# Both layers in one block, layer 1's first batch prepared inside layer 0, and each head's sums turned by DMAs through memory

## The chip, the cores and the metric

The kernel runs on one core of a Trainium2 chip. The engines of a core work side by side, each on its own queue of instructions, and wait for each other by semaphores: TensorE (PE) multiplies matrices, VectorE (DVE) and ScalarE (ACT) work element by element, GpSimd (POOL) does the same and reductions across partitions, SyncE (SP) issues the DMAs. The metric is the device time of one execution in microseconds (us); smaller is better.

## What is computed

x has 8 batches of 2048 nodes with 256 features, adj is a 2048 x 2048 matrix of 0 and 1. Both layers add what they compute to their input. Layer 0 attends with 4 heads of 64, a softmax over each of 8 chunks of 256 neighbours apart; layer 1 weighs with the exponential of a sum of a source and a target term (both leaky), again with 4 heads of 64. Cut to what matters, from the reference (parts left out are marked):

```python
def _L0_gnn_ref(x, adj_matrix, Wq, bq, Wk, bk, Wv, bv, Wo, bo, gamma, beta):
    ...
    scores = jnp.einsum('bhnd,bhjcd->bhnjc', q, kc) / jnp.sqrt(jnp.asarray(Dh, dtype=q.dtype))
    scores = jnp.clip(scores, -10.0, 10.0)
    mask = adj_matrix.reshape(N, Nc, CHUNK)[None, None]
    scores = jnp.where(mask == 0, jnp.asarray(-10.0, scores.dtype), scores)
    attn = jax.nn.softmax(scores, axis=-1)
    ctx = jnp.einsum('bhnjc,bhjcd->bhnd', attn, vc)
    ctx = ctx.transpose(0, 2, 1, 3).reshape(B, N, Dout)
    out = ctx @ Wo.T + bo
    out = out + x
    ...
    out = (out - mu) * jax.lax.rsqrt(var + EPS) * gamma + beta

def _L1_gnn_ref(h, adj, W, a):
    ...
    e = e_src[:, :, None, :] + e_dst[:, None, :, :]
    e = jnp.where(e >= 0, e, ALPHA * e)
    mask = (adj > 0)[None, :, :, None]
    e = jnp.where(mask, e, NEG_INF)
    attn = jax.nn.softmax(e, axis=2)
    h_prime = jnp.einsum('bijh,bjhd->bihd', attn, q)
    return jax.nn.elu(h_prime.reshape(B, N, H * D))

# layer 0, then layer 1
h = jnp.maximum(_layernorm(x, axis=-1), 0.0)
x = x + _L0_gnn_ref(h, adj, ...)
h = jnp.maximum(_layernorm(x, axis=-1), 0.0)
x = x + _L1_gnn_ref(h, adj, L1_gnn_W, L1_gnn_a)
```

## The kernel before

Both layers are written engine by engine, with semaphores set by hand; each is a block of its own with its own SBUF and PSUM, and layer 1's engines begin when layer 0's block has ended. Between them the layers pass x1 (layer 0's result) and near (the mask, one byte an entry) through memory.

**Layer 0** (`layer0`) goes through 512 chunks: batch b (8), pair of heads pr (2), and 32 chunks c of a pair, in four quarters of eight. For each chunk TensorE makes the scores of the chunk two ahead, `total` (the sums of the softmax) and `apply` (the weighted values); VectorE clips (L562) and normalises (L575), ScalarE takes the exponential (L405), logarithm (L417) and inverse (L429), POOL adds tiles (L326) and parts (L334). Behind the chunks, a group at a time in a single PSUM bank `pj`, TensorE does what the next pair or batch needs (`behind`): the turning of h, and the projections for q, k and v; h itself is loaded, its statistics taken and its relu made in the first half of the batch before. The last batch has no batch behind it, and so leaves these out. After its last chunk come the eight context groups (`project_context`), which are added to the rest on VectorE, statistics (L523, L530), the gain and the shift (L600, L604) of the last rows, and the stores.

**Layer 1** (`layer1`) first prepares batch 0: it loads x1 and the mask, makes statistics and h, turns h, projects it (L1422, sixteen groups; each gives the 256 values of a tile and 8 sums that the weights were extended by), counts on TensorE which rows have no neighbour ("lone", L1506, L1513), sums h for the mean of all rows (L1429), takes the largest target term over all rows by a reduction across partitions on POOL (L1107), and makes r and q from it (L1166, L1157). r is turned (L1434), sent to memory (L1144, s_rows) and spread over all partitions.
Then each batch has 64 steps: head n (4) times 16 tiles jt. VectorE weighs a tile (L1291) into one of four buffers p (128x2048), and TensorE multiplies it: eight products into num (L1476) and four into den (L1480). Behind the steps TensorE has groups at fixed steps, in two PSUM banks that alternate, and each waits for the release of the group two before: the turning of the next batch's h (steps 29 to 32), its projections (two a step at 37 to 44), the mean at 46 and the turning of r at 54.
A head's end is worked off behind the next head, n: after its last step ScalarE copies the sums (den, L1174), VectorE the products (num, L1301, after weighing 3 of head n). TensorE turns them in three groups, one after each of the steps 1, 2 and 3 of head n (L1446: the sums, then two halves of the products). ScalarE takes the turned sums out (L1182), VectorE adds the lone rows, inverts and scales (L1308, L1310, L1315, `finish_sums`, after weighing 6), ScalarE takes the exponential of the negative part, VectorE ends the elu and adds x1 (L1325, L1329, after weighing 10 or 12), and SP stores. `order` is the list of all groups in a batch; `released` gives what frees a group's bank.

Of the kernel before, what the change touches and what calls it, by code (L numbers as in the profile page):

```python
# [32 lines left out]
def layer0(nc, x, adjT, wqT, bq, wkT, bk, wvT, bv, bv_cols, woT, bo, gamma, beta, near, x1):  # L33
# [33 lines left out]
    with ExitStack() as ctx_:  # L67
        def sb(name, shape, dt):
            return ctx_.enter_context(nc.sbuf_tensor(name, shape, dt))

        def sem(name):
            return ctx_.enter_context(nc.semaphore(name))

        limit = sb("a_limit", [P, NT, N], I8)
        h = sb("a_h", [P, NT, F], F32)
        xr = sb("a_xr", [P, RING, 2, F], F32)
        o = sb("a_o", [P, NT, F], F32)
        hT = sb("a_hT", [P, KT, N], F32)
        v = sb("a_v", [P, NT, F], F32)
        ctxT = sb("a_ctxT", [P, PAIRS, N], F32)  # L80
        q_st = sb("a_q_st", [P, 2, N], F16)
        kh_st = sb("a_kh_st", [P, 2, N], F16)
        kl_st = sb("a_kl_st", [P, 2, N], F16)
        k_hi, k_lo = sb("a_k_hi", [P, N], F16), sb("a_k_lo", [P, N], F16)
        q_hi, q_lo = sb("a_q_hi", [P, N], F16), sb("a_q_lo", [P, N], F16)
        e = sb("a_e", [P, SLOTS, 2, IW], F32)
        wq, wk = sb("a_wq", [P, KT, F], F32), sb("a_wk", [P, KT, F], F32)
        wv, wo = sb("a_wv", [P, KT, F], F32), sb("a_wo", [P, KT, F], F32)
        bq_c, bk_c = sb("a_bq", [P, PAIRS], F32), sb("a_bk", [P, PAIRS], F32)
        bv_r, bo_r = sb("a_bv", [P, F], F32), sb("a_bo", [P, F], F32)  # L90
        gamma_r, beta_r = sb("a_gamma", [P, F], F32), sb("a_beta", [P, F], F32)
        both = sb("a_both", [P, 2, 2, IW], F32)
        part = sb("a_part", [P, 2, IW], F32)
        eps_c = sb("a_eps", [P, 1], F32)
        ident = sb("a_ident", [P, P], F32)
        ones = sb("a_ones", [P, D], F32)
        stats = sb("a_stats", [P, NT, 6], F32)
        mv = sb("a_mv", [P, NT, 2], F32)
        rstd_x, shift_x = sb("a_rstd_x", [P, NT], F32), sb("a_shift_x", [P, NT], F32)
        rstd_r, shift_r = sb("a_rstd_r", [P, NT], F32), sb("a_shift_r", [P, NT], F32)  # L100
        rstd_o, shift_o = sb("a_rstd_o", [P, NT], F32), sb("a_shift_o", [P, NT], F32)
        sc = ctx_.enter_context(nc.psum_tensor("a_sc", [P, 4, IW], F32))
        num = ctx_.enter_context(nc.psum_tensor("a_num", [P, 2, IW], F32))
        den = ctx_.enter_context(nc.psum_tensor("a_den", [P, IW], F32))
        pj = ctx_.enter_context(nc.psum_tensor("a_pj", [P, IW], F32))

        weights_in = sem("a_weights_in")
        adj_in = [sem(f"a_adj_in{k}") for k in range(STAGES)]
        mask_built = sem("a_mask_built")
        limit_made = sem("a_limit_made")  # L110
        near_stored = [sem(f"a_near_stored{k}") for k in range(NEAR)]
        const_ready = sem("a_const_ready")
        x_begun = [sem(f"a_x_begun{k}") for k in range(X_IN)]
        last_ready = sem("a_last_ready")
        last_stored = sem("a_last_stored")
        x_in = sem("a_x_in")
        xr_in = [sem(f"a_xr_in{k}") for k in range(RING)]
        o_in = sem("a_o_in")
        beta_added = sem("a_beta_added")
        pair_done = sem("a_pair_done")  # L120
        x1_stored = sem("a_x1_stored")
        stats_made = sem("a_stats_made")
        waited = sem("a_waited")
        mv_ready = sem("a_mv_ready")
        pool_step = sem("a_pool_step")
        log_ready = sem("a_log_ready")
# [729 lines left out]

# [699 lines left out]
```

## Time and profile before

| | us |
|---|---|
| median of 3 runs | 4259.91 |
| lowest and highest | 4255.98, 4260.97 |
| the profiled execution, its own time | 4256.97 |
| its span in the profile | 4255.2 |
| TensorE busy | 4077.0 (96%) |
| VectorE busy | 3359.2 (79%) |
| ScalarE busy | 2560.8 (60%) |
| POOL busy | 1946.6 (46%) |

The span is that of the traced work; the execution's own time has a little around it. Busy time counts instructions that compute. POOL works in layer 0 only, but for one reduction a batch in layer 1. A share tells how full an engine is over the whole span, and not at which place another one is waited for; the views by stretch, the chain of waits (the chain that ended last, followed back from the end) and the timeline tell that. Layer 0's chunks take the first 2595 us, layer 1's steps the time from 2700 us on.

### The profile page before, as it was taken

The page shows a single profiled execution, that of the slowest core. Times are in us where ns is not written, and L with a number is a line of the kernel's source. Part 1 is how long each engine was busy: PE and PEld are TensorE (multiplying, and loading weights), DVE is VectorE, ACT ScalarE, POOL GpSimd, SP SyncE. Part 2 cuts the span into 40 slices and gives each one's busy share as a digit, 9 for nine tenths or more (in the row PEclk, how much of TensorE's full clock was granted, in tenths as well). Part 3 has the DMA queues.
Part 4 walks back from the last instruction along what each step waited for, and adds up shares of the span by engine and source line. Part 5 has one row for each costly group of instructions (what it writes and reads, how often), then busy time and mean ns, then how long its engine had stood idle before and what let it go on. Part 6 is the DMA issues. An engine that isn't in the chain of part 4 may idle for free. (4 is left out here: it accounts for less than half of the span.)

```text
span 4255.2 us, 110443 instructions
## 1 busy us (share of the span) xinstructions
PE 4077.0 (96%) x48140; PEld 1510.3 (35%) x48140; DVE 3359.2 (79%) x3642; ACT 2560.8 (60%) x4338; POOL 1946.6 (46%) x1109
## 2 busy tenths in 40 slices
PE   6999999999999999999999995899999999999998
PEld 2334334334334334334334332333333333333332
DVE  7776776776776776776776775689898989989898
ACT  6886886886887887887887886332323232222310
POOL 1787787787787787787787794000000000000000
PEclk9999999999999999999999998899999999999999
DMA  7012022022022022022022022202122121202021
GB/s 282 19 34 59 23 62 59 22 64 59 22 63 59 22 64 59 22 63 59 22 63 59 21 63 83 71 21 86 51 55 68 33 82 30 81 21 81 21 66 25
DMA packets 261506, 235.76 MB, mean 55 GB/s; under 512 B 141856, under 2 KB 230304, under 8 KB 254880
## 3 DMA queue, kind: packets, MB, share of 16 engines
q1 hardware_dynamic: 261024, 228.70, 18.6%
q8 instruction: 380, 6.23, 0.6%
q14 instruction: 102, 0.84, 0.1%
HBM read 140.31 MB, written 38.01 MB: 42 GB/s over the span
## 5 line engine op out<-in xcount | busy, mean ns | idle before, releaser
L326 POOL TENSOR_TENSOR a_both<-a_e 128x1024 f32<-128x1024 f32 x512 | 1222.5, 2388 | 649.6 <-PE a_den L795 482.6
L1291 DVE SCALAR_TENSOR_TENSOR b_p<-b_r,b_q,b_mask 128x2048 f32<-128x2048 f32 x512 | 1184.4, 2345 | 132.8 <-PE b_den L1480 123.0
L405 ACT ACTIVATE a_e<-a_e 128x1024 f32<-128x1024 f32 x1024 | 1056.7, 1055 | 279.2 <-DVE a_e L562 265.2
L562 DVE SCALAR_TENSOR_TENSOR a_e<-a_sc,a_limit 128x1024 f32<-128x1024 f32 x1024 | 1201.5, 1215 | 22.9 <-PE a_sc L726 21.9
L785 PE MATMUL a_num<-a_e,a_v 128*32 128x512 f32 x8192 | 973.1, 593 | 28.3 <-DVE a_part L575 20.9
L1476 PE MATMUL b_num<-b_p,b_u 128*32 128x512 f32 x8192 | 978.1, 595 | 17.2 <-DVE b_p L1291 17.2
L726 PE MATMUL a_sc<-a_q_st,a_kh_st 128*32 128x512 f16 x8192 | 811.4, 380 | 18.7 <-DVE a_e L562 14.0
L726 PE MATMUL a_sc<-a_q_st,a_kl_st 128*32 128x512 f16 x8192 | 809.9, 379 | 0.0
L1107 POOL PARTITION_ALL_REDUCE b_top<-b_dmax x8 | 3.0, 372 | 1377.4 <-DVE b_dmax L1280 1325.8
L575 DVE TENSOR_TENSOR a_part<-a_num,a_part 128x512 f32<-128x512 f32 x448 | 308.9, 690 | 400.9 <-ACT a_part L429 399.2
L429 ACT ACTIVATE a_part<-a_den 64x512 f32<-64x512 f32 x1024 | 605.6, 591 | 25.3 <-POOL a_ctxT L334 5.1
L334 POOL TENSOR_TENSOR a_ctxT<-a_ctxT,a_part 128x512 f32<-128x512 f32 x448 | 582.3, 1300 | 1.5 <-DVE a_part L575 1.2
L1480 PE MATMUL b_den<-b_p,b_g 128*32 128x512 f32 x4096 | 534.1, 593 | 0.0
L785 PEld LDWEIGHTS a_num<-a_e,a_v 128*32 128x32 f32 x8192 | 252.7, 110 | 562.7 <-issue 397.0
L1476 PEld LDWEIGHTS b_num<-b_p,b_u 128*32 128x32 f32 x8192 | 251.7, 110 | 551.8 <-issue 513.0
L726 PEld LDWEIGHTS a_sc<-a_q_st,a_kh_st 128*32 128x32 f16 x8192 | 231.0, 97 | 341.7 <-DVE a_e L562 116.3
L726 PEld LDWEIGHTS a_sc<-a_q_st,a_kl_st 128*32 128x32 f16 x8192 | 232.1, 97 | 254.2 <-issue 88.7
L795 PE MATMUL a_den<-a_both,a_ones 128*32 128x512 f32 x2048 | 267.4, 596 | 18.6 <-POOL a_both L326 9.9
L1174 ACT ACTIVATE b_den_s<-b_den 128x512 f32<-128x512 f32 x32 | 18.9, 592 | 403.9 <-PE b_den L1480 403.7
L417 ACT ACTIVATE a_den<-a_den 128x512 f32<-128x512 f32 x256 | 148.9, 582 | 171.5 <-PE a_den L795 169.9
L1480 PEld LDWEIGHTS b_den<-b_p,b_g 128*32 128x32 f32 x4096 | 133.4, 110 | 306.9 <-issue 306.9
L1134 ACT ACTIVATE b_hv<-b_pj 128x256 f32<-128x256 f32 x128 | 49.1, 383 | 202.4 <-PE b_pj L1422 202.4
(134 smaller groups left out, 2884.1 us busy)
## 6 DMA issues: line engine op xcount, KB each, us to landing
b_r<-s_rows SPq DMA_DIRECT2D x32, 1024.0 KB, 6.5
a_kh_st<-a_k_hi SPq DMA_DIRECT2D x128, 128.0 KB, 2.3
a_kl_st<-a_k_lo SPq DMA_DIRECT2D x128, 128.0 KB, 2.3
a_h<-x SPq DMA_DIRECT2D x8, 2048.0 KB, 9.1
a_o<-x SPq DMA_DIRECT2D x8, 2048.0 KB, 8.4
b_hv<-x SPq DMA_DIRECT2D x32, 512.0 KB, 5.8
b_xr<-x SPq DMA_DIRECT2D x32, 512.0 KB, 4.2
out<-b_xr SPq DMA_DIRECT2D x32, 512.0 KB, 3.8
```

The source lines that it names most:

```text
L326: nc.gpsimd.tensor_tensor(both[:, ch % 2, :, :], e[:, s, :, :], e[:, s + 1, :, :], ALU.add).then_inc(both_ready, 1)
L334: nc.gpsimd.tensor_tensor(columns(ch), columns(ch), part[:, ch % 2, :], ALU.add).then_inc(ctx_added, 1)
L405: nc.scalar.activation(tile, tile, ACT.Exp, scale=float(D) ** -0.5).then_inc(p_ready, 1)
L429: last = nc.scalar.activation(part[half * D:(half + 1) * D, ch % 2, :], src, ACT.Exp, scale=-1.0)
L562: nc.vector.scalar_tensor_tensor(e[:, slot(at), :, :], sc[:, 2 * (jt % 2):2 * (jt % 2) + 2, :], -EDGE, spread(limit[:, jt % NT, ib * IW:(i ...
L575: nc.vector.tensor_tensor(to, num[:, ch % 2, :], part[:, ch % 2, :], ALU.mult).then_inc(normed, 1)
L726: last = nc.tensor.matmul(out[mine, :], w[:, mine], src, start=start, stop=stop)
L785: last = nc.tensor.matmul(num[g * DH:(g + 1) * DH, ch % 2, :], v[:, jt, d0:d0 + DH], e[:, slot(JC * ch + i), hd, :], start=(i == 0), stop= ...
L795: last = nc.tensor.matmul(den[g * DH:(g + 1) * DH, :], ones[:, 0:DH], both[:, g // 2, g % 2, :], start=True, stop=True)
L1291: nc.vector.scalar_tensor_tensor(p[:, jt % PB, :], r[:, n, :], q[:, n, jt:jt + 1], mask[:, jt, :], ALU.max, ALU.mult).then_inc(p_ready, 1)
L1476: nc.tensor.matmul(num[c * DH:(c + 1) * DH, s, half, :], u[:, jt, n * D + half * DH:n * D + (half + 1) * DH], p[:, jt % PB, c * IW:(c + 1) ...
L1480: last = nc.tensor.matmul(den[c * 32:(c + 1) * 32, s, :], g32[:, jt, n, :], p[:, jt % PB, c * IW:(c + 1) * IW], start=(jt == 0), stop=end)
```

## The change

A class `Shared` holds SBUF and PSUM for both layers, which now stand in one block (`layer0` only keeps its inputs, `layer1` runs `first_layer` and `second_layer`). Tiles of layer 0 are reused under new names: the buffers p are `s_stacks`, the spread r `s_tiles`, the values u `s_v`, and num_s, den_s and y lie in `s_ctxT`; xr and neg lie in `s_o`, small tables in `s_wv` and `s_wqk`; the eight PSUM banks are `s_bank`.

In layer 0's last batch the preparation of layer 1's batch 0 stands where the other batches prepare theirs: h is read from x1 of batch 0, its statistics, relu and turning run as in the other batches, and in the second half of the batch the weights are extended on VectorE (c = 12 to 15), sixteen projection groups run in the third quarter (two a chunk, before and after `apply`), each moved by two copies on VectorE, maxima and sums follow at c = 24 and 25, the reduction on POOL at c = 26, the scales and r and q at c = 26 to 29, and the turning of r at c = 29. The mean's product follows the last chunk. What POOL adds to the last batch's rows (beta) stands after the chunks. The gain and shift of the last rows run on VectorE behind layer 1's weighings 2 to 9, the count of lone rows on TensorE after step 9 of layer 1, and the last store of x1 in batch 0 of layer 1.

At a head's end the sums go from SBUF to memory as four rows and come back by a second DMA as 128 x 16 single elements (`turn_den`); SP waits for the first before it issues the second. Their group of transposes and ScalarE's copy are gone. The two groups for the products both stand after step 3 of the next head, and VectorE scales after weighing 9 (before 6) and ends the elu after weighing 13 or 15 (before 10 or 12).

The core of the diff (most of it is the move of functions by one level, and renamed tiles; the indentation of unchanged lines is that of the changed kernel):

```diff
-                sp.dma_start(h[:], rows_of(x, b + 1 if nxt else b)).then_inc(x_in, 16)
+            sp.dma_start(h[:], rows_of(x, b + 1) if nxt else rows_of(x1, 0)).then_inc(x_in, 16)
...
+        sp.wait_ge(behind_free, j_tail + 1)
+        sp.wait_ge(s.h_summed, KT)
+        sp.dma_start(last_x, rows_of(x, B - 1)).then_inc(last_x_in, 16)
+        sp.wait_ge(s.prep_free, s.G_PREP)
+        sp.dma_start(s_dram, s.s_rows[:]).then_inc(s.s_out, 16)
...
-                if pr == 1 and b == B - 1 and 8 <= c < 8 + G_WO:
-                    add_beta_last(c - 8)
+            if pr == 1 and b == B - 1 and c == PEAK + 2:
+                pool.wait_ge(s.dmax_ready, 1)
+                pool.sem_inc(waited, 1)
+                nc.gpsimd.partition_all_reduce(s.top[:], s.dmax[:], P, RMAX).then_inc(s.top_ready, 1)
...
+        for k in range(G_WO):
+            add_beta_last(k)
...
+        def move_mean():
+            act.wait_ge(s.mean_made, 1)
+            for quarter in range(4):
+                for c in range(4):
+                    last = nc.scalar.activation(s.mean_next[c * DH:(c + 1) * DH, :, quarter],
+                                                pj[quarter * DH:(quarter + 1) * DH, 0:PAIRS], ACT.Copy, scale=1.0 / N)
+            last.then_inc(s.mean_moved, 1)
...
+        move_mean()
...
+        def move_pj(t):
+            dve.wait_ge(behind_ready, j_pj + t + 1)
+            nc.vector.tensor_copy(h[:, t, :], pj[:, 0:F])
+            nc.vector.tensor_copy(s.sd[:, t, :], pj[:, F:FX]).then_inc(behind_free, 1)
...
+            if c // NCH == PJ // NCH:
+                move_pj(2 * (c - PJ) + 1)
+            if c == PEAK:
+                dve.wait_ge(behind_free, j_tail + 1)
+                nc.vector.reduce_max(s.dmax[:], s.sd[:, :, 4:].rearrange("p t h -> p h t"),
+                                     axis=AX_X).then_inc(s.dmax_ready, 1)
+            if c in (PEAK, PEAK + 1):
+                kt = c - PEAK
+                nc.vector.reduce_sum(s.h_sum[:, kt:kt + 1], hT[:, kt, :], axis=AX_X).then_inc(s.h_summed, 1)
+            if c == SCALE:
+                dve.wait_ge(s.top_ready, 1)
+                nc.vector.tensor_scalar(s.top_g[:], s.top[:], -ALPHA, None, ALU.mult)
+                nc.vector.tensor_scalar(s.top_q[:], s.top[:], ALPHA - 1.0, None, ALU.mult).then_inc(s.tops_scaled, 1)
...
+        def last_gain(k):
+            post(B - 1, k, tail_bank(k)).then_inc(pair_done, 1)
...
+        def project_second(t):
+            if t == 0:
+                pe.wait_ge(s.wa_step, 8)
+            pe.wait_ge(behind_free, j_pj + t + 1)
+            for kt in range(KT):
+                last = by_columns(pj[:, 0:FX], hT[:, kt, t * P:(t + 1) * P], wx[:, kt, :], kt == 0, kt == KT - 1)
+            last.then_inc(behind_ready, 1)
...
+            if c == ROWS:
+                pe.wait_ge(behind_free, j_tail + 1)
+                pe.wait_ge(s.r_ready, 1)
+                pe.sem_inc(waited, 1)
+                nc.tensor.transpose(pj[0:4 * NT, 0:P], s.r_c[:].rearrange("p h t -> p (h t)"),
+                                    ident[:]).then_inc(s.prep_ready, s.G_PREP)
...
+        make_mean()
         for g in range(G_WO):
+            if g == 0:
+                pe.wait_ge(inverse_ready, CHUNKS)
+            elif g == 1:
+                pe.wait_ge(s.mean_moved, 1)
+            else:
+                pe.wait_ge(behind_free, j_tail + g)
             wait_context(B - 1, g // 2)
...
-    G_END = 3
+    G_END = 2
...
-            behind[n * NT + 1 + k].append(("end", n - 1, k))
+            behind[n * NT + 3].append(("end", n - 1, k))
...
+        def turn_den(b, n):
+            sp.wait_ge(den_copied, b * NH + n + 1)
+            sp.sem_inc(waited, 1)
+            m = b * NH + n
+            if m == 0:
+                for k in range(M_IN):
+                    sp.wait_ge(mask_in[k], 16)
+            rows = near[4 * (n % 2):4 * (n % 2) + 4, :].bitcast(F32)
+            sp.dma_start(rows, den_s[0:P:32, n % 2, :]).then_inc(den_out, 16)
+            sp.wait_ge(den_out, 16 * (m + 1))
+            sp.dma_start(sums_s[:].rearrange("p (c k) -> p c k", c=4),
+                         rows.rearrange("c (k p) -> p c k", p=P),
+                         allow_slow_non_contiguous=True).then_inc(den_in, 16)
...
-            def take_sums(b, n, bank, begin=False):
-                act.wait_ge(end_ready, (b * NH + n) * G_END + 1)
-                if not begin:
-                    act.wait_ge(y_step, b * NH + n)
-                sums = pj[:, bank, :].rearrange("p (k c z) -> p c k z", k=TK, c=4)[:, :, :, 0]
-                nc.scalar.activation(sums_s[:].rearrange("p (c k) -> p c k", c=4), sums, ACT.Copy).then_inc(sums_taken, 1)
...
-                dve.wait_ge(sums_taken, m + 1)
+            dve.wait_ge(den_in, 16 * (m + 1))
...
+                    weigh(b, n, jt)
+                    if first:
+                        end_first_layer(i)
+                        count_lone(i)
                     if not (first and n == 0):
                         bb, nn = (b, n - 1) if n else (b - 1, 3)
                         if jt == 3:
                             take_num(bb, nn)
-                            if jt == 6:
+                        if jt == 9:
                             finish_sums(bb, nn, [at[("end", n - 1, k)] for k in range(G_END)])
-                            if jt == (12 if n == 1 else 10):
+                        if jt == (15 if n == 1 else 13):
                             finish_elu(bb, nn)
                     if i == 6:
+                        if first:
+                            dve.wait_ge(s.mean_moved, 1)
+                        else:
                         dve.wait_ge(prep_free, (b + 1) * G_PREP)
-                            if not first:
...
+            if i == 1:
+                s.last_shift()
+            if 2 <= i < 2 + 8:
+                s.last_gain(i - 2)
...
-                if group[2] == 0:
-                    return sums_taken, b * NH + group[1] + 1
-                return end_free, 2 * (b * NH + group[1]) + group[2]
+            return end_free, 2 * (b * NH + group[1]) + group[2] + 1
```

The order of instructions at three places. VectorE at the border of the layers, before: the last gain and sum of layer 0, then the preparation of batch 0 (statistics, the extension of the weights, maxima and scales), then the first weighings (L1291).

```order
L604 TENSOR_TENSOR a_o<-a_sc,a_h 128x512
L67 UNCONDITIONAL_BRANCH
L1259 UNCONDITIONAL_BRANCH
L1262 BN_STATS b_stats<-b_hv 128x6 x16
L1268 BN_AGGR b_mv<-b_stats 128x2 x16
L1274 SCALAR_TENSOR_TENSOR b_shift<-b_mv,b_rstd 128x16
...
L1396 COPY b_lone_c<-b_den 128x16
L1336 COPY b_q<-b_q_next 128x64
L1291 SCALAR_TENSOR_TENSOR b_p<-b_r,b_q,b_mask 128x2048 x7
```

The same place now, from the aggregation of layer 0's last statistics on (L1488 weighs, L707 and L711 are the gain and the sum of layer 0's last rows):

```order
L637 BN_AGGR s_mv<-s_stats 128x2 x16
L1456 UNCONDITIONAL_BRANCH
L1533 COPY s_wv<-s_wv 128x64
L1488 SCALAR_TENSOR_TENSOR s_stacks<-s_tiles,s_wv,s_limit 128x2048 x2
L699 SCALAR_TENSOR_TENSOR a_shift_o<-s_mv,a_rstd_o 128x16
L1488 SCALAR_TENSOR_TENSOR s_stacks<-s_tiles,s_wv,s_limit 128x2048
L707 TENSOR_TENSOR s_bank<-s_bank,a_gamma 128x512
L711 TENSOR_TENSOR s_o<-s_bank,s_hT 128x512
L1488 SCALAR_TENSOR_TENSOR s_stacks<-s_tiles,s_wv,s_limit 128x2048
```

The weighings follow the aggregation, and the gain and sum have moved in between them. VectorE at the end of head 1, worked off in head 2, before:

```order
L1301 SCALAR_TENSOR_TENSOR b_num_s<-b_lone_b,b_mean_c,b_num 128x512 x2
L1291 SCALAR_TENSOR_TENSOR b_p<-b_r,b_q,b_mask 128x2048 x3
L1308 TENSOR_TENSOR b_den_c<-b_sums_s,b_lone_c 128x16
L1310 RECIPROCAL b_rz<-b_den_c 128x16
L1315 TENSOR_TENSOR b_y<-b_pj,b_rz 128x16x32 x2
L1291 SCALAR_TENSOR_TENSOR b_p<-b_r,b_q,b_mask 128x2048 x4
L1325 SCALAR_TENSOR_TENSOR b_y<-b_y,b_neg 128x1024
L1329 SCALAR_TENSOR_TENSOR b_xr<-b_y,b_xr 128x1024
```

and now:

```order
L1498 SCALAR_TENSOR_TENSOR s_ctxT<-s_part,s_wqk,s_bank 128x512 x2
L1488 SCALAR_TENSOR_TENSOR s_stacks<-s_tiles,s_wv,s_limit 128x2048 x6
L1505 TENSOR_TENSOR s_wqk<-s_wqk 128x16
L1507 RECIPROCAL s_wqk<-s_wqk 128x16
L1512 TENSOR_TENSOR s_ctxT<-s_bank,s_wqk 128x16x32 x2
L1488 SCALAR_TENSOR_TENSOR s_stacks<-s_tiles,s_wv,s_limit 128x2048 x4
L1522 SCALAR_TENSOR_TENSOR s_ctxT<-s_ctxT,s_o 128x1024
L1526 SCALAR_TENSOR_TENSOR s_o<-s_ctxT,s_o 128x1024
```

The scaling stands three weighings later. TensorE there, from the end of step 33 to the first projections at step 37, before (L1446 turns, L1422 projects):

```order
L1446 MATMUL b_pj<-b_ident,b_den_s 128x128 x4
L1476 MATMUL b_num<-b_p,b_u 32x512 x8
L1480 MATMUL b_den<-b_p,b_g 32x512 x4
L1446 MATMUL b_pj<-b_ident,b_num_s 128x128 x4
L1476 MATMUL b_num<-b_p,b_u 32x512 x8
L1480 MATMUL b_den<-b_p,b_g 32x512 x4
L1446 MATMUL b_pj<-b_ident,b_num_s 128x128 x4
L1476 MATMUL b_num<-b_p,b_u 32x512 x8
L1480 MATMUL b_den<-b_p,b_g 32x512 x4
L1476 MATMUL b_num<-b_p,b_u 32x512 x8
L1480 MATMUL b_den<-b_p,b_g 32x512 x4
L1422 MATMUL b_pj<-b_wx,b_hT 32x264 x16
```

and now, from the end of step 35:

```order
L1634 MATMUL s_bank<-s_ident,s_ctxT 128x128 x8
L1664 MATMUL s_bank<-s_stacks,s_v 32x512 x8
L1668 MATMUL s_bank<-s_stacks,s_halves 32x512 x4
L1664 MATMUL s_bank<-s_stacks,s_v 32x512 x8
L1668 MATMUL s_bank<-s_stacks,s_halves 32x512 x4
L1613 MATMUL s_bank<-s_wqk,s_hT 32x264 x16
```

One group of four is gone, the other two stand together, and the projections are where they were.

## Rows read from the trace of the kernel before

**Rows 1.** Windows: start:end, us, busy us and count by engine, clock, DMA, GB/s.
```profile
2595.00:2700.00 105.00, 46.03 (x661) 28.63 (x661) 37.57 (x109) 50.64 (x157) 10.24 (x13) 0.73 0.28 100
2708.00:2740.00 32.00, 32.00 (x302) 9.87 (x296) 32.00 (x24) 2.34 (x9) 0.00 (x0) 1.00 0.39 99
2890.00:2967.00 77.00, 76.38 (x700) 23.58 (x696) 75.59 (x75) 14.32 (x35) 0.00 (x0) 1.00 0.22 63
2981.40:3037.90 56.50, 56.50 (x626) 22.19 (x620) 42.47 (x26) 13.70 (x50) 0.00 (x0) 1.00 0.10 23
```

**Rows 2.** Chain of waits at the border: start, us, what.
```profile
2664.17 14.45 PE b_pj L1422 x256
2678.61 3.47 PE b_den L1506 x64
...
2683.50 5.56 issue
```

**Rows 3.** Windows of layer 0's second half: batch 6's third quarter, batch 7's last two.
```profile
2207.35:2251.10 43.75, 43.75 (x544) 15.71 (x540) 29.25 (x32) 38.02 (x55) 32.44 (x20) 1.00 0.01 2
2524.30:2560.30 36.00, 32.49 (x420) 12.54 (x416) 23.68 (x26) 32.87 (x47) 33.28 (x21) 1.00 0.01 1
2560.30:2594.70 34.40, 30.47 (x384) 11.46 (x384) 23.06 (x24) 30.00 (x42) 33.93 (x21) 1.00 0.01 2
```

**Rows 4.** Timeline at the border: start, us, engine, line, operation, out<-in, count.
```profile
2618.26 1.17 DVE L530 BATCH_NORM_AGGREGATE a_mv<-a_stats 128x2 f32<-128x6 f32 x16
...
2625.81 0.69 DVE L600 TENSOR_TENSOR a_sc<-a_sc,a_gamma 128x512 f32<-128x512 f32 x1
...
2683.09 2.81 ACT L1139 ACTIVATE b_mean_next<-b_pj 32x2 f32<-32x2 f32 x16 [3.96 <-PE b_pj L1429]
```

**Rows 5.** DMAs: queue totals; then out<-in, count, KB each, us to landing.
```profile
q1 hardware_dynamic: 261024, 228.70, 18.6%
...
b_xr<-x SPq DMA_DIRECT2D x32, 512.0 KB, 4.2
...
b_mask<-near SPq DMA_DIRECT2D x4, 1024.0 KB, 12.6
...
s_rows<-b_s_rows SPq DMA_DIRECT2D x8, 32.0 KB, 1.8
```

**Rows 6.** Windows of L562, first halves of batches 6 and 7: VectorE's busy time.
```profile
1974.38:2137.45 163.07, 75.01 (x64) 1.00 0.15 40
2294.88:2454.40 159.52, 75.12 (x65) 1.00 0.15 41
```

**Rows 7.** Timeline at the end of head 1, steps 31 to 37.
```profile
2989.98 1.04 PE L1480 MATMUL b_den<-b_p,b_g 128*32 128x512 f32 x8
...
2993.34 0.57 ACT L1174 ACTIVATE b_den_s<-b_den 128x512 f32<-128x512 f32 x1
2993.72 1.04 PE L1480 MATMUL b_den<-b_p,b_g 128*32 128x512 f32 x8
...
2997.02 1.04 PE L1480 MATMUL b_den<-b_p,b_g 128*32 128x512 f32 x8
...
2998.13 2.35 DVE L1291 SCALAR_TENSOR_TENSOR b_p<-b_r,b_q,b_mask 128x2048 f32<-128x2048 f32 x1 [0.95 <-PE b_den L1480]
...
3000.39 0.17 DVE L1308 TENSOR_TENSOR b_den_c<-b_sums_s,b_lone_c 128x16 f32<-128x16 f32 x1
...
3000.89 0.69 DVE L1315 TENSOR_TENSOR b_y<-b_pj,b_rz 128x512 f32<-128x512 f32 x1
...
3003.61 1.04 PE L1480 MATMUL b_den<-b_p,b_g 128*32 128x512 f32 x8
...
3006.19 1.04 PE L1480 MATMUL b_den<-b_p,b_g 128*32 128x512 f32 x8
```

**Rows 8.** Timeline behind the last step.
```profile
4242.56 0.60 ACT L1174 ACTIVATE b_den_s<-b_den 128x512 f32<-128x512 f32 x1 [28.14 <-PE b_den L1480]
...
4244.18 0.18 DVE L1308 TENSOR_TENSOR b_den_c<-b_sums_s,b_lone_c 128x16 f32<-128x16 f32 x1 [0.21 <-ACT b_sums_s L1182]
```

More of the change, by code:

```diff
@@ L710, in _ @@
[L710 to L730 removed]
+                post(k, tail_bank(k))
@@ new lines, in _ @@
+        pe.wait_ge(group_free, G_FIRST + 4)
+        scores(0)
+        scores(1)
+        for ch in range(CHUNKS):
+            if ch + 2 < CHUNKS:
+                scores(ch + 2)
+            if ch % 2:
+                total(ch // 2)
+            c = ch % C_PR
+            if ch >= CHUNKS - C_PR and c // NCH == PJ // NCH:
+                project_second(2 * (c - PJ))
+            apply(ch)
+            behind(ch)
+            if ch >= CHUNKS - C_PR:
+                second_layer(c)
+        make_mean()
@@ L879, in layer1 @@
     MEAN, ROWS = G_PREP - 2, G_PREP - 1
+    LONE = 9
     assert NH == 4 and KT == 2 and NT == 16 and N == 4 * IW
@@ new lines, in second_layer, with small @@
+    r_c, s_rows, g, q_next = s.r_c, s.s_rows, s.g, s.q_next
+    dmax, top, top_g, top_q = s.dmax, s.top, s.top_g, s.top_q
+    h_sum, mean_next = s.h_sum, s.mean_next
+    ones_h = sb("b_ones_h", [P, 32], F16)
+    q = s.q
+    after_w = KT * FX
+    def small(*shape):
+        nonlocal after_w
+        size = math.prod(shape)
+        flat = s.wqk[:, after_w:after_w + size]
+        after_w += size
+        return flat if len(shape) == 1 else flat.rearrange("p (a b) -> p a b", a=shape[0])
+    lone_c, sums_s, rz, den_c, log_var = [small(NT) for _ in range(5)]
@@ new lines, in second_layer, with groups_of, bank_of @@
+    num_copied = sem("b_num_copied")
+    end_ready = sem("b_end_ready")
+    end_free = sem("b_end_free")
+    neg_ready = sem("b_neg_ready")
+    neg_exp = sem("b_neg_exp")
+    elu_step = sem("b_elu_step")
+    out_ready = sem("b_out_ready")
+    block = s.block
+    assert G_PREP == s.G_PREP
+    def groups_of(first, nxt):
+        return [g for g in order if (nxt or g[0] == "end") and not (first and g[:2] == ("end", -1))]
+    def bank_of(first, nxt):
+        begin = G_PREP if first else G_PREP + len(groups_of(True, True))
+        assert len(groups_of(False, True)) % 2 == 0
+        return {g: (begin + i) % 2 for i, g in enumerate(groups_of(first, nxt))}
```

2403 lines of the change are left out of this document (1211 added, 1192 removed).

## The prediction, made before the changed kernel was timed

> **What bounds the kernel now.** A share of busy time over the whole span hides three places with different limits, so I read windows first, then the chain of waits and the timeline at the places that the change touches. Between the last chunk of layer 0 and the first weighing of layer 1 lie 105 us in which TensorE is busy for 46.03 and VectorE for 37.57: nothing bounds that stretch but its own chain [rows 1]. The chain of waits through it shows what it is made of: among other pieces 14.45 us of projections, 3.47 of counting the lone rows and 5.56 in which the all-reduce on POOL is set up ("issue") [rows 2]. Inside layer 1 there are two kinds of heads. In heads 0 and 1 both engines are full: VectorE has 75.59 of 77 us, TensorE 76.38. In head 2 TensorE alone sets the pace: 56.50 of 56.50 with VectorE at 42.47. In batch 0's head 0 VectorE is busy for 32.00 of 32 [rows 1]. Layer 0's chunks pass through every engine; a quarter with eight projection groups in it ran 43.75 us, the last two quarters, which have none, 36.00 and 34.40 [rows 3].
>
> **Part B, the border.** Layer 1's preparation for batch 0 leaves this stretch altogether, and so do the gain and the store of layer 0's last rows. By the order of VectorE the last rows ahead of the first weighing are now the aggregation of the statistics, which ended at 2618.26 + 1.17 = 2619.4 [rows 4], and a small copy. TensorE's context groups, which feed the statistics, stand behind the mean's product, and the second of them waits for its 16 copies on ScalarE, 2.81 us before [rows 4]. So the 105.0 us from 2595.0 become 2619.4 + 2.8 + 0.7 for the mean's product and the copy - 2595.0 = 27.9. The mask's first quarter, sent when the last chunk is clipped, lands in 12.6 [rows 5], ahead of that. B = -77.1. Ends: -80 if the mean's copies hide, -70 if the loads or the groups are 7 us late.
>
> **Part A, the last batch of layer 0 becomes longer.** It takes over what left the border. Its first half gets the loading, statistics and relu that the other batches have: 163.07 against 159.52 us, +3.55 [rows 6]. In the third quarter of its second half sixteen projection groups come in, two a chunk, each with two copies on VectorE. That quarter ran 36.00 with TensorE busy for 32.49; with eight groups of layer 0 in it batch 6 took 43.75 with TensorE full [rows 3]. Sixteen groups cost 14.45 [rows 2], so TensorE alone needs 32.49 + 14.45 = 46.9. I take 44.5, nearer to the measured full quarter, since some of these products fall in gaps at the quarter's edges: +8.5 (7.75 to 10.9). In the last quarter POOL is busy for 33.93 of 34.40 [rows 3], and the all-reduce is put in the middle of its chunk work: 5.56 [rows 2] and the reduction itself, under half a microsecond, have no cover: +5.9 (0 if the set-up shortens there). The sums, scales and the turning of r hide, VectorE being busy for 23.06 of 34.40 and TensorE for 30.47. A = +18; ends +11.3 (3.55 + 7.75) and +40 (rival 2).
>
> **Part C, batch 0 of layer 1.** Layer 0's last gains and adds move between the weighings 2 to 9 on VectorE, which is full there. Eight pairs of 128x512 operations at 0.69 [rows 4], the lone-row comparison, of the same size, and a few small ones: 16 x 0.69 + 0.69 + 0.3 = +12.0. TensorE's count (3.47) [rows 2] and its turning hide under these 12. Ends +8 and +16.
>
> **Part D, a head's end.** Three groups of transposes become two. A step with one group takes 2997.02 - 2993.72 = 3.30, a plain one 3006.19 - 3003.61 = 2.58, so one group costs 0.72; a step with two takes 2993.72 - 2989.98 = 3.74 and pays 1.16 [rows 7]. Per head 3 x 0.72 = 2.16 becomes 1.16: 1.0 saved. In heads 2 and 3 of a batch this counts, 2.0; in heads 0 and 1, where VectorE is full too, between 0 and 2.0 of it counts.
> Against this stands a wait that the change makes. Before, VectorE scaled a head's sums after weighing 6 and had emptied its two banks when the projections came. Now it does so after weighing 9. The first two projection groups, at step 37, use the same two alternating banks, and weighing 41 (the ninth of head 2, counted from 0) can start only when TensorE has let go of step 37's buffer, four back. So TensorE stands behind its own step while VectorE weighs, adds, inverts and scales: in the old trace from 2998.13, a weighing's start, to 3000.89 + 0.69, the end of the first scaling, 3.5 us [rows 7]. All later steps are queued behind these projections. The same binds the turning of r at step 54 to the scaling after weighing 57: 3.5 less one step of 2.6, 0.9. Per batch with a next one: 3.5 + 0.9 - 2.0 = +2.4, less up to 2.0 from heads 0 and 1; I take +1.3, seven times +9 (+3 to +17; -28 if neither wait occurs, rival 3). The last batch has no projections: four savings of 1.0, -4 (0 to -4).
>
> **Part E, the tail.** Before, the copy of the last head's sums began at 4242.56 and took 0.60; their use began at 4244.18, 1.0 after its end [rows 8]. Now they go out (1.8, as the 32 KB of s_rows), SP waits, and they come back as 2048 single elements. No row shows single elements. The nearest are the 2048 runs of 256 bytes of a head's part of x, 4.2 [rows 5]. From above: 128 packets on each of 16 engines at the mean of a packet, 18.6% x 16 x 4255.2 / 261024 = 48.5 ns, are 6.2, and with the 1.8 of a small transfer 8.0 [rows 5]. I take the middle, 6.1: 1.8 + 6.1 + 0.3 for SP - 1.0 = +7.2. Ends: +2.9 with 1.8 for the way in, +13.7 with 12.6 as the mask's quarter.
> In the middle of a batch the same round trip is free as long as it is there when VectorE uses it. In the old trace the copy ends at 2993.34 + 0.57 and the use is at 3000.39 [rows 7]; three steps of 2.6 later is about 3008.2, which leaves 14.3, less 2.1 for the way out: 12.2 us for the way in.
> The way back is a turn made by the pattern of a plain DMA. The Trainium skill, "DMA: Bandwidth & Descriptors", section "Rules for kernel authors", speaks against it: it tells that such a transpose is 19 times slower than the hardware's, and that a strided last dimension becomes one descriptor per element. With 19 x 1.8 = 34 us for the way in, an estimate from that page and the row of s_rows, the time would be near 4860 by the working of rival 1; no row of this trace bears on it.
>
> **The sum.** -77.1 + 18 + 12 + 9 - 4 + 7.2 = -34.9. The profiled execution took 4256.97 (span 4255.2, and 1.8 around it); the median of the runs is 2.9 higher. 4256.97 - 34.9 = 4222.
>
> **Rivals.**
> Rival 1, slower: the sums come back late. VectorE stands at the scaling, the weighings behind it wait, and TensorE runs dry. Head 1 of each batch pays beyond 12.2 us, the other heads beyond about 15.8 (3.5 later, since nobody waits for their banks), the tail beyond 6.1. The gain is gone when 8 (x - 12.2) + (x - 6.1) = 34.9, at x = 15.4; at x = 20 it costs 8 x 7.8 + 24 x 4.2 + 13.9 = 177, so 4399. For it: runs 64 times shorter than those of the nearest row. Against: it is 8 KB in as many runs as that row, which took 4.2. Chance 0.10.
> Rival 2: the border's work hides less in the last batch. If the third quarter costs 10.9, the all-reduce 5.9, and POOL's wait for the maxima and VectorE's for the result 10 each (both engines serve every chunk), A is +40: 4244. Chance 0.13.
> Rival 3: the waits at steps 37 and 54 do not appear, because VectorE runs further ahead than I read, and every head saves its 1.0: D is -28 instead of +9, 4185. Chance 0.05. Against: four buffers are all there are.
> That the change does not take the preparation out of the border can't be: the order shows the first weighing right behind the aggregation.
>
> **How the numbers follow.** The forecast, 0.72, is 4222; its own spread from A, D and E is about 4205 to 4237. Rivals 1 to 3 have 0.10, 0.13 and 0.05. For 8 in 10 the range takes in the forecast's spread, rival 2 and the nearer side of rival 3: 4197 to 4248. A measurement of this kernel can tell about 0.2%, 8.5 us, from no change. Faster by more than that: 0.72 + 0.05 + 0.08 of rival 2 = 0.85; within: 0.05; slower: 0.10.
>
> **What would show it.** B: the first weighing 28 us behind the last chunk. A: the last batch of layer 0 about 18 longer, its third quarter near 44 and its fourth near 40. C: batch 0's first head 12 longer. D: TensorE idle for 3.5 us ahead of the first projection of each batch, with a scaling of VectorE as what ended it, and heads 0 and 1 hardly shorter. E: the sums land within 12 us, and the tail is 7 longer. The prediction is wrong if the way back takes over 15 us, or if the last batch of layer 0 grows by over 35.

## The result, and the profile after

The changed kernel takes 4244.55 us (median of 7 runs, 4243.03 to 4245.84), the kernel before 4257.67 (7 runs beside it): a ratio of 0.9968, with a 95% interval of 0.9957 to 0.998. It is faster by 13 us where 35 were forecast. The time lies inside the range, but 22 us above the forecast, and two terms of the sum are to blame. The profiled execution has a span of 4242.8, 12.4 less than before.

Windows of all engines in the changed kernel (columns as in [rows 1]): the border of the layers, the third and the last quarter of layer 0's last half-batch, and three stretches around step 37 of batch 1:

```profile
2625.90:2653.90 28.00, 20.25 (x309) 10.28 (x305) 14.78 (x45) 23.59 (x84) 19.49 (x16) 1.00 0.79 298
2529.94:2573.40 43.46, 42.52 (x608) 18.59 (x604) 32.29 (x55) 33.90 (x48) 31.02 (x18) 1.00 0.01 2
2573.40:2625.90 52.50, 36.84 (x464) 13.40 (x455) 31.17 (x36) 30.08 (x47) 32.47 (x21) 0.87 0.13 41
...
2960.00:2973.60 13.60, 13.60 (x126) 4.27 (x116) 12.21 (x7) 1.28 (x7) 0.00 (x0) 1.00 0.09 2
2973.60:2977.20 3.60, 0.03 (x5) 0.01 (x1) 3.44 (x5) 0.00 (x0) 0.00 (x0) 0.89 0.00 0
2977.20:2982.00 4.80, 4.80 (x49) 1.90 (x52) 0.54 (x1) 2.90 (x6) 0.00 (x0) 0.73 0.00 0
```

The border is what was forecast: from the end of the last clip (2625.87) to the first weighing (2653.97, in the chain below) 28.1 us in place of 105.0 [rows 1]. The third quarter is near its forecast too (43.46; 44.5 were expected, 36.00 before [rows 3]). The last quarter is not: 52.50 in place of 34.40 [rows 3]. The chain of waits through it (start, us, what) shows why:

```profile
2594.83 3.31 issue
2598.14 0.39 POOL s_top L433
...
2598.61 9.57 issue
2608.18 1.25 POOL s_o L403
...
2613.01 1.93 PE s_bank L947 x8
2614.95 3.31 PE s_bank L937 x16
...
2653.97 4.62 DVE s_stacks L1488 x2
```

L433 is the reduction across partitions, now in the middle of POOL's chunk work. It has a set-up ahead of it, which was expected (3.31 of it lie on this chain). Behind it stand another 9.57 us in which POOL does nothing and no other engine is waited for, until its next ordinary addition (L403) begins. The chunks stand still for that long. TensorE pays once more behind it: it had no work for 13.18 us, and then its 8 products of L947 and 16 of L937 take 1.93 and 3.31, where the same numbers took 0.86 and 1.72 at 2579.36 and 2581.10. The granted clock was 0.52 from 2613.00 to 2618.26, near the lower of its two levels, 1.2 GHz of 2.4. That is 2.7 us of the quarter.

In layer 1 the view of waits (engine, line, releaser: us in total, times, longest) has the two waits that the prediction read from the order:

```profile
PE s_bank L1613 <- DVE s_ctxT L1512: 25.0, 7, 3.6
...
PE s_bank L1625 <- DVE s_ctxT L1512: 7.6, 7, 1.1
```

Seven of each, 3.6 us ahead of the first projection of a batch (L1613) and 1.1 ahead of the turning of r (L1625). The timeline at the first of them, in batch 1 (start, us, engine, line):

```profile
2972.58 1.04 PE L1668 MATMUL s_bank<-s_stacks,s_halves 128*32 128x512 f32 x8
2973.69 2.35 DVE L1488 SCALAR_TENSOR_TENSOR s_stacks<-s_tiles,s_wv,s_limit 128x2048 f32<-128x2048 f32 x1 [0.22 <-PE s_bank L1668]
...
2976.45 1.29 DVE L1512 TENSOR_TENSOR s_ctxT<-s_bank,s_wqk 128x512 f32<-128x512 f32 x2
2977.20 3.26 PE L1613 MATMUL s_bank<-s_wqk,s_hT 128*32 128x264 f32 x32 [3.57 <-DVE s_ctxT L1512]
...
2982.00 1.03 PE L1668 MATMUL s_bank<-s_stacks,s_halves 128*32 128x512 f32 x8
2982.86 1.95 PE L1613 MATMUL s_bank<-s_wqk,s_hT 128*32 128x264 f32 x32
```

TensorE stands for 3.57 us. Then its projections take 3.26 where the same ones last 1.95 in the next steps, because the granted clock fell: 0.89 in the idle stretch and 0.73 in the 4.8 us behind it, a mix of its two levels of 1.2 and 2.4 GHz, after 1.00 ahead of it (windows above). The projections stand behind the products of step 37 and so lengthen the step after it, 38. From one end of den to the next that step lasts 9.4 us here (2973.62 to 2983.03), and 9.4 to 11.0, on average 9.8, over the seven batches; the corresponding one before lasts 4.36. So the wait costs 5.5 on average and not 3.5.

The sums' way through memory is short. The list of DMAs (count, KB each, us to landing):

```profile
q1 hardware_dynamic: 327280, 229.23, 19.3%
...
s_wqk<-near SPq DMA_DIRECT2D x32, 8.0 KB, 3.0
...
s_rows<-s_wv SPq DMA_DIRECT2D x8, 32.0 KB, 2.2
```

2048 single elements land in 3.0 us, where 6.1 were taken and 4.2 was the nearest row [rows 5]. The queue has 66,256 packets more than before [rows 5], about the 32 x 2048 = 65,536 elements. At the tail, the answer to [rows 8], the transfer is issued and the use begins as follows:

```profile
4228.76 0.35 SPq L1245 DMA_DIRECT2D s_wqk<-near  x1
4231.78 0.18 DVE L1505 TENSOR_TENSOR s_wqk<-s_wqk 128x16 f32<-128x16 f32 x1 [3.98 <-DMA s_wqk<-near]
```

Where the 12.4 us of the span come from, taken from the starts of VectorE's clips and weighings in both traces:

| part | forecast | measured |
|---|---|---|
| B, border | -77.1 | -76.9 (105.0 to 28.1) |
| A, last batch of layer 0 | +18 | +30.2 (298.5 to 328.7) |
| C, head 0 of batch 0 | +12 | +13.3 (39.2 to 52.5) |
| D, heads of batches 0 to 6 | +9 | +21.3 (batches 1 to 6: 195.4 to 198.6) |
| D, last batch | -4 | -3.5 (171.0 to 167.5) |
| E, tail | +7.2 | +2.1 |
| start of the kernel | 0 | +1.1 |
| sum | -34.9 | -12.4 |

The tail in this table begins at the end of the last weighing. From the copy of the last head's sums, where the forecast of E began, to the end it is longer by more: 16.4 us (from 4226.40) in place of 12.6 (from 4242.56), +3.8. TensorE ends its last step 1.6 us nearer behind VectorE's last weighing than before, which takes this off again.

### The profile page after: what moved, and what is told of

It reads as the page before. It is cut to its first block, busy times and chain, and to the rows that moved or that the text cites. A ratio compares the mean times of both kernels' runs of the same rounds, so it can differ in the third digit from the quotient of the medians.

```text
span 4242.8 us, 110168 instructions
## 1 busy us (share of the span) xinstructions
PE 4061.0 (96%) x48012; PEld 1487.9 (35%) x48012; DVE 3372.1 (79%) x3684; ACT 2541.2 (60%) x4253; POOL 1938.2 (46%) x1105
## 4 chain that ended last, share of the span: by engine, by line
PE 64%; DVE 23%; ACT 7%; issue 4%; POOL 1%; DMA 0%; SPq 0%; DVEq 0%; POOLq 0%
PE s_bank L878 24%; PE s_bank L937 15%; PE s_bank L1664 12%; DVE s_stacks L1488 11%; PE s_bank L1668 6%; DVE s_tiles L669 5%; PE s_bank L947 4%; ACT s_tiles L472 3%; PE s_bank L1613 3%; ACT s_part L496 2%; DVE s_stats L1459 1%; DVE s_part L682 1%; PE s_bank L870 1%; DVE s_stats L630 1%; DVE s_bank L707 1%
## 5 line engine op out<-in xcount | busy, mean ns | idle before, releaser
L389 POOL TENSOR_TENSOR s_tiles<-s_tiles 128x1024 f32<-128x1024 f32 x512 | 1220.6, 2384 | 684.1 <-PE s_bank L947 507.8
L1488 DVE SCALAR_TENSOR_TENSOR s_stacks<-s_tiles,s_wv,s_limit 128x2048 f32<-128x2048 f32 x512 | 1185.3, 2345 | 159.4 <-PE s_bank L1668 154.9
L472 ACT ACTIVATE s_tiles<-s_tiles 128x1024 f32<-128x1024 f32 x1024 | 1057.4, 1055 | 290.8 <-DVE s_tiles L669 276.9
L669 DVE SCALAR_TENSOR_TENSOR s_tiles<-s_bank,s_limit 128x1024 f32<-128x1024 f32 x1024 | 1201.4, 1215 | 27.5 <-PE s_bank L878 26.7
L878 PE MATMUL s_bank<-s_stacks 128*32 128x512 f16 x16384 | 986.1, 379 | 21.9 <-DVE s_tiles L669 17.1
L937 PE MATMUL s_bank<-s_tiles,s_v 128*32 128x512 f32 x8192 | 974.2, 594 | 27.8 <-DVE s_part L682 20.9
L1664 PE MATMUL s_bank<-s_stacks,s_v 128*32 128x512 f32 x8192 | 978.5, 595 | 21.7 <-DVE s_stacks L1488 21.7
L496 ACT ACTIVATE s_part<-s_bank 64x512 f32<-64x512 f32 x1024 | 605.8, 592 | 32.3 <-POOL s_ctxT L397 12.0
L397 POOL TENSOR_TENSOR s_ctxT<-s_ctxT,s_part 128x512 f32<-128x512 f32 x448 | 576.3, 1286 | 1.5 <-DVE s_part L682 1.2
L1668 PE MATMUL s_bank<-s_stacks,s_halves 128*32 128x512 f32 x4096 | 533.6, 593 | 0.0
L937 PEld LDWEIGHTS s_bank<-s_tiles,s_v 128*32 128x32 f32 x8192 | 252.3, 110 | 560.5 <-issue 397.4
L947 PE MATMUL s_bank<-s_tiles,a_ones 128*32 128x512 f32 x2048 | 268.0, 597 | 22.9 <-POOL s_tiles L389 15.0
```

Of the source, the lines that this page charges most:

```text
L389: nc.gpsimd.tensor_tensor(both[:, ch % 2, :, :], e[:, s, :, :], e[:, s + 1, :, :], ALU.add).then_inc(both_ready, 1)
L397: nc.gpsimd.tensor_tensor(columns(ch), columns(ch), part[:, ch % 2, :], ALU.add).then_inc(ctx_added, 1)
L472: nc.scalar.activation(tile, tile, ACT.Exp, scale=float(D) ** -0.5).then_inc(p_ready, 1)
L496: last = nc.scalar.activation(part[half * D:(half + 1) * D, ch % 2, :], src, ACT.Exp, scale=-1.0)
L669: nc.vector.scalar_tensor_tensor(e[:, slot(at), :, :], sc[:, 2 * (jt % 2):2 * (jt % 2) + 2, :], -EDGE, spread(limit[:, jt % NT, ib * IW:(i ...
L878: last = nc.tensor.matmul(out[mine, :], w[:, mine], src, start=start, stop=stop)
```

## The experiments

**e1: the reduction without POOL.** Two things could make the last quarter long: POOL's change to a reduction and back, or VectorE's added sums and waits.

```diff
-                nc.gpsimd.partition_all_reduce(s.top[:], s.dmax[:], P, RMAX).then_inc(s.top_ready, 1)
...
+            if c == PEAK + 1:
...
+                nc.tensor.transpose(pj[0:4, 0:P], s.dmax[:], ident[:]).then_inc(max_turned, 1)
...
+                nc.vector.reduce_max(max_one, pj[0:4, 0:P], axis=AX_X).then_inc(max_step, 1)
...
+                nc.vector.tensor_tensor(max_cut, ident[0:4, 0:4], max_one.broadcast_to([4, 4]),
+                                        ALU.mult).then_inc(max_step, 1)
...
+                    last = nc.tensor.matmul(pj[k * DH:(k + 1) * DH, P:P + 4], ones[0:4, :], max_cut,
+                                            start=True, stop=True)
```

> The reduction across partitions in layer 0's last batch is made without POOL: TensorE turns the 128 x 4 maxima, VectorE takes four maxima and lays them on a diagonal, TensorE spreads them; scales, r and q follow two chunks later. All else as in the changed kernel. Theory (POOL pays 5.8 us to change to the reduction and 9.6 us to change back, with the chunks waiting for it): the last quarter of layer 0 goes from 51.2 to 36 to 38 us, the time from 4244.5 to about 4230 (4227 to 4233). Rival (the quarter is long because VectorE's sums over 2048 and the waits for the result stand in the way of the chunks): those remain, 4241 to 4246.

Measured: 4231.2 us (4230.4 to 4232.1), ratio to the kernel before 0.9938 (0.9923 to 0.9952). The last quarter, in the windows of this kernel:

```profile
2573.40:2610.90 37.50, 34.95 (x473) 13.27 (x461) 30.08 (x39) 28.64 (x39) 32.36 (x20) 1.00 0.18 58
```

37.50 in place of 52.50, with VectorE as busy as in the changed kernel (30.08 and 31.17) and the same sums in it. So the rival falls: with VectorE's sums in place the quarter is short. The granted clock is 1.00 over the quarter, in place of 0.87. On the chain shown above, POOL's two gaps, the reduction and TensorE's slow work make 3.31 + 9.57 + 0.39 + 2.7 = 16.0 us, which covers the 15.0 that go. What is left over the kernel before, 37.5 - 34.4 = 3 us, was not taken apart; VectorE's additions and the small steps of e1 itself lie in it. (The 51.2 of the expectation ends at the start of the last clip, 52.50 at its end.)

**e2: scaling after weighing 6.** The edit is two numbers for when VectorE scales and ends the elu.

```diff
-                        if jt == 9:
+                        if jt == 6:
...
-                        if jt == (15 if n == 1 else 13):
+                        if jt == (12 if n == 1 else 10):
```

> VectorE scales a head's sums after weighing 6 again (not 9) and ends the elu after 10 or 12 (not 13 or 15); the sums still come by DMA. Theory (TensorE's step 38 is 5.5 us and its step 55 1.1 us too long in each of seven batches, because the two banks are released after weighing 9): both are gone, 7 x 6.6 = 46 us less, 4198 (4194 to 4206). Rival 1 (the sums are not back by weighing 6, the later place was needed): VectorE stands at the scaling in every head, 4240 or more. Rival 2 (the long step is made by the transfer of single elements, not by the wait): 4242 to 4247.

Measured: 4203.47 us (4202.98 to 4206.8), ratio 0.9874 (0.9859 to 0.9889). Step 38 lasts 4.36 again and step 55, behind the turning of r, 2.94 (4.07 in the changed kernel); a batch lasts 192.6 in place of 198.6. Neither rival holds: the sums are back by weighing 6, and the projections run at full speed beside the same transfers. The time is 5 us over the expected 4198: the batches gain 6.0 each and not 6.6, and the tail grows by 1.4. Where the rest of the 6.6 goes, the steps of TensorE show: step 29, in head 1, where VectorE is full, takes 3.26 again, as before the change, in place of 2.58.

**e3: scaling after weighing 8.** The same edit with 8, and 12 or 14. It shortens the wait without taking it away, and so tells whether the further 1.9 us belong to the idle time.

> VectorE scales after weighing 8 and ends the elu after 12 or 14. The wait ahead of the first projection should shrink from 3.6 to 3.6 - 2.6 = 1.0 us, the one at the turning of r to nothing (1.1). Theory A (the further 1.9 us of that step, with the granted clock at 0.73, come from TensorE having stood idle so long, and go with a short wait): step 38 lasts 4.4 + 1.0, 7 x (4.5 + 1.1) = 39 us less, 4205. Theory B (the 1.9 us stay with any wait there): 7 x (2.6 + 1.1) = 26 us less, 4219.

Measured: 4207.03 us (4206.5 to 4211.29), ratio 0.9884 (0.9868 to 0.9901), theory A. The view of waits:

```profile
PE s_bank L1613 <- DVE s_ctxT L1512: 7.0, 7, 1.0
```

The step is 5.56 us, that is 4.36 + 1.2. Idle for 1.0 us in each of the seven batches, the engine lost 0.2 beyond the wait, and the granted clock was 1.00 during the wait and behind it (batch 1); idle for 3.6, it lost 1.9 on average.

**e4: e1 and e2 together.**

> The edits of e1 and e2 together. If both theories hold and the two costs lie apart (one in layer 0, one in layer 1), they add: 4244.5 - 15 - 46 = 4183 (4177 to 4190), ratio to the kernel before 0.983. If either is hidden behind the other's gain, the time stays over 4195.

Measured: 4190.17 us (4189.5 to 4192.58), ratio 0.9842 (0.9828 to 0.9857). The gains add: 13.4 from e1 and 41.1 from e2 make 54.5, and 4244.55 - 54.5 = 4190. The time is at the upper end of the expectation, as e2 alone was over its own. This version is faster than both kernels.

**e5 and e6: what the reduction's price belongs to.** In e5 POOL makes the same reduction twice in a row; in e6 again one chunk later, with ordinary work between. Both compute nothing new.

```diff
-                nc.gpsimd.partition_all_reduce(s.top[:], s.dmax[:], P, RMAX).then_inc(s.top_ready, 1)
+                nc.gpsimd.partition_all_reduce(s.top[:], s.dmax[:], P, RMAX).then_inc(again, 1)
+            if pr == 1 and b == B - 1 and c == PEAK + 3:
+                pool.wait_ge(again, 1)
+                pool.sem_inc(waited, 1)
+                nc.gpsimd.partition_all_reduce(s.top[:], s.dmax[:], P, RMAX).then_inc(s.top_ready, 1)
```

(The diff is that of e6; e5 has the second reduction without the condition on c.)

> POOL makes the same reduction twice, one right after the other, at chunk 26 of layer 0's last half-batch. Theory (the price is the change from ordinary work to a reduction, 5.8 us, and back, 9.6 us, paid once however many reductions stand between): under 1.5 us more than the changed kernel, 4244.5 to 4246. Rival (each reduction costs what stands around it, 15.8 us): 4258 to 4261.

> The reduction is made at chunk 26 and once more at chunk 27, with POOL's adding of tiles and parts between. Theory A (every change to a reduction and back costs 15 us): 4258 to 4262, two gaps of about 5.8 and two of about 9.6 us on POOL. Theory B (only the first use of each kind of work pays, as something is loaded once): 4245 to 4248 with small gaps at the second.

Measured: e5 4243.98 us (ratio 0.9969, 0.9958 to 0.9981), no dearer than one reduction; e6 4256.16 us (ratio 0.9994, 0.9985 to 1.0004), 11.6 more than the changed kernel; 9.2 of these lie in the last quarter (61.7 in place of 52.5). POOL's timeline in e5 (start, us, line; in brackets the idle time before):

```profile
2597.64 0.39 POOL L434 PARTITION_ALL_REDUCE s_top<-s_dmax  x1 [6.20 <-issue]
2598.13 0.37 POOL L436 PARTITION_ALL_REDUCE s_top<-s_dmax  x1
2607.40 1.25 POOL L404 TENSOR_TENSOR s_o<-s_o,a_bo 128x512 f32<-128x512 f32 x1 [8.90 <-issue]
```

and in e6:

```profile
2598.18 0.39 POOL L434 PARTITION_ALL_REDUCE s_top<-s_dmax  x1 [6.21 <-issue]
2607.69 1.25 POOL L404 TENSOR_TENSOR s_o<-s_o,a_bo 128x512 f32<-128x512 f32 x1 [9.12 <-issue]
...
2618.31 0.39 POOL L438 PARTITION_ALL_REDUCE s_top<-s_dmax  x1 [5.83 <-issue]
2625.63 1.27 POOL L404 TENSOR_TENSOR s_o<-s_o,a_bo 128x512 f32<-128x512 f32 x1 [6.94 <-issue]
```

The second reduction in a row begins at once. With four ordinary instructions between, the whole price returns, 5.83 ahead and 6.94 behind. So it is paid at each change from ordinary work to a reduction and at each change back, not once for the program and not for each reduction. That is theory A, at 12.8 idle us rather than 15; the time lies 2 us below its range and 8 above that of theory B. A load of 2 MB (s_hT from x) falls into the first gap behind a reduction in both runs and in the changed kernel: the DMA engines' busy share is 0.59 over that gap in e6, and 0.00 over the second one. So the load does not make the gap; whether it lengthens it from 6.94 to 9 us is not shown. What POOL does in these gaps was not tried.

**e7 and e8: one half of the change at a time.** e7 is the kernel before with the new end of a head alone; e8 is the changed kernel with the old end of a head. The core of e7's edit (e8 turns it round):

```diff
-    G_END = 3
+    G_END = 2
...
-                behind[n * NT + 1 + k].append(("end", n - 1, k))
+                behind[n * NT + 3].append(("end", n - 1, k))
...
-                dve.wait_ge(sums_taken, m + 1)
+                dve.wait_ge(den_in, 16 * (m + 1))
...
-                            if jt == 6:
+                            if jt == 9:
```

> The kernel before with only the head's end of the change: sums through memory, two groups of transposes after step 3, scaling after weighing 9, elu after 13 or 15. By the changed kernel's trace a batch takes 198.6 us in place of 195.3, the last one 167.6 in place of 171.0, the tail 21.8 in place of 19.7: 7 x 3.3 - 3.4 + 2.1 = +22, 4279 (4274 to 4284). Rival (the longer batches come from the shared memory layout or the preparation inside layer 0, not from the head's end): 4250 to 4260.

> The changed kernel with the head's end of the kernel before: three groups of transposes after steps 1, 2 and 3, the sums taken out by ScalarE, scaling after weighing 6. What is left is the one block and the preparation in layer 0. Theory: batches of 195.3, a last one of 171.0 and a tail of 19.7 come back, 4244.5 - 22 = 4223 (4219 to 4227), that is -76.9 at the border, +31 in layer 0's last batch and +13 in batch 0. Rival (the border's gain needs the new head's end, or batches stay long): 4235 or more.

Measured: e7 4280.49 us, ratio 1.0052 (1.0035 to 1.0069); e8 4222.26 us, ratio 0.9917 (0.9903 to 0.9932). Both as expected. In e7, on the old memory layout and with two blocks, the wait is the same:

```profile
PE b_pj L1429 <- DVE b_y L1322: 25.2, 7, 3.7
```

The head's end as the change has it is a loss of 23 us by itself (e7), and the move of the preparation, border and longer last batch together, a gain of 35 (e8).

**e9 and e10: how much the way through memory may take.** The way in is made three or five times before VectorE may go on.

```diff
+            for k in range(2):
+                sp.dma_start(sums_s[:].rearrange("p (c k) -> p c k", c=4),
+                             rows.rearrange("c (k p) -> p c k", p=P),
+                             allow_slow_non_contiguous=True).then_inc(den_out, 16)
+                sp.wait_ge(den_out, 16 * (3 * m + 2 + k))
```

> The changed kernel with each head's sums brought in three times, one transfer after the other (two added), before VectorE may use them: the way in lasts 3.0 + 2 x 3.1 = 9.2 us. Theory (inside a batch the round trip is free up to a way in of about 12.9 us, from 2963.09 to the use at 2975.96 in the changed kernel's trace; only the tail sees it): +6.2, 4251 (4249 to 4254). Rival (the transfer is already waited for, or SP's waiting delays the loads and stores behind it): 32 heads pay, over 4270.

> The same with five transfers: the way in lasts 3.0 + 4 x 3.1 = 15.4 us. Theory: head 1 of seven batches pays 15.4 - 12.9 = 2.5 us ahead of its scaling, 18 in all, perhaps a little more by the granted clock, the other heads nothing, the tail 12.4: 4275 (4268 to 4288). Rival (the free span is as long for every head and over 15.4): only the tail, 4257.

Measured: e9 4252.43 us (4250.44 to 4255.59), ratio 0.9987 (0.9977 to 0.9997); e10 4306.67 us (4301.89 to 4307.88), ratio 1.0111 (1.0091 to 1.013). With 9 us for the way in the time is inside the expectation, and almost only the tail pays (27.1 from the end of the last weighing, 21.8 in the changed kernel). With 15 us more pays than either side expected. The waits of e10:

```profile
DVE s_stats L1464 <- DMA s_h<-x: 33.5, 6, 6.0
...
DVE s_wqk L1510 <- DMA s_wqk<-near: 12.2, 7, 2.4
```

Head 1's scaling waits as worked out (12.2 in seven batches, the longest 2.4). Three times as much goes to VectorE's statistics of the next batch (L1464): the load of h stands on SP's queue behind the wait for head 3's sums, and comes 5.6 us late in six batches. The tail has 11.2. These are 57 of the 62 us; the rest was not taken apart.

## Why the prediction was wrong, step by step

**B was right**, in its mechanism and its size: 28.1 us of 27.9, with the first weighing behind the aggregation and the small copy, and the mean's copies in the chain.

**A missed in one term, the last quarter's "the all-reduce is put in the middle of its chunk work", at +5.9.** It counted the set-up ahead of the reduction and nothing behind it. The trace of before shows the set-up ahead of the reduction, and I priced that. What follows it could not show there: in the kernel before POOL does only reductions after the first one, and so never changes back. The nearest row carried one half of the price. The last quarter cost 18.1 more and not 5.9. Without POOL's reduction (e1) 15.0 of it are gone, 13.4 of the whole time, and e6 buys the price a second time for 11.6. Part of it is TensorE at the lower clock behind its gap, 2.7, which the term did not count either. The other terms were near: +3.6 for the first half (3.55), +7.5 for the third quarter (8.5), and 0.9 for the second quarter, which was put at nothing.

**C was nearly right**: 13.3 for 12.

**D named the two waits, their places and their causes, and got one size wrong.** "3.5 us" for the wait at step 37 was measured as 3.57, "0.9" at step 54 as 1.09, seven times each. But the step that waits is longer by 5.5 on average and not by 3.5: the sum priced the wait alone and left out the slow work behind it, at a granted clock of 0.73. e3 shows that this part goes with the long idle time. Heads 0 and 1 gave 0.9 between them (45.9 to 45.0, 45.6 to 45.6), inside the 0 to 2.0 that were allowed. So 3.2 us a batch in place of 1.3. The rule of the Trainium skill that bears on this, "TensorE: Matmul & The Clock Gate", "Why this matters for your kernels", advises against longer gaps in TensorE's work, as the clock drops behind them; the windows agree, with 0.73 behind the gap of 3.57 us and 1.00 ahead of it, and 1.00 behind the 1.0 us of e3.

**E was too high in the way in**: 3.0 and not 6.1. From the copy on, where the sum began, +7.2 less these 3.1 is near the 3.8 measured; that the tail grew by only 2.1 is TensorE's shorter lag, which the sum did not have. The row of 256-byte runs was the better neighbour, and the mean packet the worse one, being that of far larger packets. By the Trainium skill, "DMA: Bandwidth & Descriptors", section "Rules for kernel authors", a strided last dimension becomes one descriptor per element; the packets counted above agree. The 34 us that the prediction estimated from that section's factor of 19 did not come: 3.0, against 2.2 for the rows of s_rows in the same trace. The estimate had laid the factor on a plain transfer, while the section compares with the hardware's own transpose, which no run here made.

**The rivals.** Rival 1 did not occur, at 3.0 us. Its first step held in e9 and e10 (with a way in of 9 us nobody waits for the sums inside a batch, with 15 us head 1 waits up to 2.4), but it left out SP's queue, which costs more. Rival 2's time, 4244, is the one measured, but not by its own way: it put A at +40 by waits for the maxima and for the result, where A was +30 by POOL's change back, and the rest came from D. Rival 3 is excluded by the waits themselves.

## What to carry to other kernels

An operation of another kind in the middle of an engine's steady work can have a price on both sides of it, as the reduction on POOL here; a trace in which nothing of the old kind follows shows only one. When a release is moved later, follow its buffers to the next user in the order: here three weighings' delay cost more than the transposes saved, and putting the release back was worth 41 us. An idle gap on TensorE is priced with the slow work behind it, not by its length alone: here 1.9 us more behind 3.57 idle us, 2.7 behind 13.18, and 0.2 behind 1.0.

## What the runs showed of the hardware that was not expected

POOL stood idle for 5.8 to 6.2 us ahead of a reduction across partitions that followed ordinary additions, and for 6.9 to 9.7 us ahead of the next addition; a second reduction right behind the first started within 0.1 us. A DMA of 2048 single 4-byte elements from memory landed in 3.0 us, against 4.1 to 4.2 for 2048 runs of 256 bytes. After 3.57 us without work TensorE ran 32 matmuls in 3.26 us in place of 1.95, at a granted clock of 0.73 over the 4.8 us from their start; after 1.0 us without work it ran them in 1.99 at 1.00.
